# An eight-row product tile for the query product of the heads stage

### Which function is being tuned?

```python
kv = jnp.einsum('bhil,bhjl->bijhl', k_, v_)           # k_ and v_ are both ctx
y = irfft(rfft(kv, n=2*L) * rfft(ssm_kernel, n=2*L))[..., :L]
out = y + kv * D[None, None, None, :, None]
out = jnp.einsum('bijhl,bhil->bjhl', out, q_)         # q_ is x after the first norm
x = _layernorm(x + out); x = _layernorm(x + ffn(x))   # ffn: rounded activations, 512 -> 2048 -> 512
```

### What does the change do?

- `z` becomes eight rows ("segments") of 12 per batch row, of which eight columns are summed. The part of an "up" diagonal that runs past column 8 is written once more, by a new VectorE instruction of 144 products, to columns 0 to 2 of a neighbouring segment, and the overflow columns are not read. The "down" products go to segments of their own. Nothing has to be zeroed.
- The order on VectorE is turned: wrapped part, two "down" instructions, then (after the semaphore `z_wrapped`) the "up" one, which covers the columns beside the wrapped values and signals `z_done`.
- GpSimd adds up in three instructions instead of four: 512, 256 and 128 sums per partition.
- VectorE may refill `z` after `sum2_done` (the first of the sums) instead of `att_done`.
- In VectorE's step `mean_of_out` moves ahead of `scale_of_g`, and its waits to the front of the step.
- The sum of value blocks (`sum_blocks`) stays on VectorE.

```diff
-        z = sb("z", [P, 2, T, 4 * PLANE])
-        sum2 = sb("sum2", [P, T, 2 * PLANE])
-        sum1 = sb("sum1", [P, T, PLANE])
+        z = sb("z", [P, 2, T, SEGS * SEG])          # SEG = 12, SEGS = 8
+        sum2 = sb("sum2", [P, T, 4 * HD])
+        sum1 = sb("sum1", [P, T, 2 * HD])
...
+                def times_q_dn(head, tb):
...
                     if tb >= 2:
-                        dve.wait_ge(att_done, head.count(4, tb - 1))
+                        dve.wait_ge(sum2_done, head.count(4, tb - 1))
                     elif head.c >= 1:
-                        dve.wait_ge(att_done, head.back(1).count(4, tb + 3))
+                        dve.wait_ge(sum2_done, head.back(1).count(4, tb + 3))
...
+                    nc.vector.tensor_tensor(view(z[:, b, :, :], 6 * SEG, (SEGS * SEG, T), (-2 * SEG, 3), (1, 3)),
+                                            view(conv, 3 * HD + 5, (ROW64, T), (-7, 3), (1, 3)),
+                                            view(q, 5, (W2, T), (1, 3), (1, 3)), ALU.mult).then_inc(z_wrapped, 1)
+                    nc.vector.tensor_tensor(view(z[:, b, :, :], SEG, (SEGS * SEG, T), (2 * SEG, 3), (1, HD)),
+                                            view(conv, HD, (ROW64, T), (HD, 3), (1, HD)),
+                                            view(q, 1, (W2, T), (1, 3), (1, HD)), ALU.mult)
+                    nc.vector.tensor_tensor(view(z[:, b, :, :], 7 * SEG, (SEGS * SEG, T), (4, 2), (1, 4)),
+                                            view(conv, 4 * HD, (ROW64, T), (0, 2), (1, 4)),
+                                            view(q, 4, (W2, T), (4, 2), (1, 4)), ALU.mult)
+
+                def times_q_up(head, tb):
...
+                    dve.wait_ge(z_wrapped, head.count(4, tb + 1))
+                    nc.vector.tensor_tensor(view(z[:, b, :, :], 0, (SEGS * SEG, T), (2 * SEG + 1, 4), (1, HD)),
+                                            view(conv, 0, (ROW64, T), (HD, 4), (1, HD)),
+                                            view(q, 0, (2 * HD, T), (0, 4), (1, HD)), ALU.mult).then_inc(z_done, 1)
...
                 def body(n):          # VectorE
-                    if h1.exists():
-                        times_q_dn(h1, 3)
-                    if h3.exists():
-                        scale_of_g(h3)
-                    if n.exists():
-                        times_q_up(n, 0)
-                        times_q_dn(n, 0)
-                    if n.back(-1).exists():
-                        products_first(n.back(-1))
                     if n.back(5).exists():
                         dve.wait_ge(o_steps, n.back(5).count(3, 2))
...
-                    if n.back(-1).exists():
-                        products(n.back(-1))
+                    if h1.exists():
+                        times_q_up(h1, 3)
                     if n.back(5).exists():
                         mean_of_out(n.back(5))
+                    if h3.exists():
+                        scale_of_g(h3)
+                    if n.exists():
+                        times_q_dn(n, 0)
+                        times_q_up(n, 0)
+                    if n.back(-1).exists():
+                        products_first(n.back(-1))
+                        products(n.back(-1))
...
                 def add_up(head, tb):  # GpSimd
-                    nc.gpsimd.tensor_tensor(sum2[:, :, :], z[:, b, :, 0:half], z[:, b, :, half:2 * half], ALU.add).then_inc(sum2_done, 1)
+                    nc.gpsimd.tensor_tensor(sum2[:, :, :].rearrange("p t (s j) -> p t s j", j=HD),
+                                            view(z[:, b, :, :], 0, (SEGS * SEG, T), (SEG, half), (1, HD)),
+                                            view(z[:, b, :, :], half * SEG, (SEGS * SEG, T), (SEG, half), (1, HD)), ALU.add).then_inc(sum2_done, 1)
...
-                    nc.gpsimd.tensor_tensor(sum1[:, :, :], sum2[:, :, 0:PLANE], sum2[:, :, PLANE:half], ALU.add).then_inc(sum1_done, 1)
+                    nc.gpsimd.tensor_tensor(sum1[:, :, :], sum2[:, :, 0:2 * HD], sum2[:, :, 2 * HD:4 * HD], ALU.add).then_inc(sum1_done, 1)
...
-                    nc.gpsimd.tensor_tensor(sum1[:, :, DN:DN + 3], sum1[:, :, DN:DN + 3], sum1[:, :, HD:HD + 3], ALU.add).then_inc(sum1_more, 1)
-                    pool.wait_ge(sum1_more, head.count(4, tb + 1))
```

More of the change, by code:

```diff
@@ L1157, in heads_block @@
 def heads_block(nc, w, early, dram):
-    PLANE = 20
-    DN = 12
+    SEG = 12
+    SEGS = 8
     FAR = 4
@@ L1231, in heads_block @@
         conv_full = early["conv_full"]
-        z_zeroed = sem("z_zeroed")
+        g_floor = sem("g_floor")
         eps_made = sem("eps_made")
@@ L1239, in heads_block @@
         sum1_done = sem("sum1_done")
-        sum1_more = sem("sum1_more")
+        z_wrapped = sem("z_wrapped")
         att_done = sem("att_done")
@@ L1618, in sum_blocks @@
                     nc.vector.tensor_tensor(kv_sum[:, head.buf, :, :], kv[head.buf][:, 0:T, :], kv[head.buf][:, T:2 * T, :], ALU.add).then_inc(kv_summed, 1)
-                def times_q_up(head, tb):
+                def times_q_dn(head, tb):
                     b = tb % 2
@@ L1624, in times_q_up @@
                         dve.wait_ge(qx_done, head.count(1, 1))
-                    if head.c == 0 and tb < 2:
-                        dve.wait_ge(z_zeroed, 1 + 2 * tb)
                     if tb >= 2:
-                        dve.wait_ge(att_done, head.count(4, tb - 1))
+                        dve.wait_ge(sum2_done, head.count(4, tb - 1))
                     elif head.c >= 1:
-                        dve.wait_ge(att_done, head.back(1).count(4, tb + 3))
+                        dve.wait_ge(sum2_done, head.back(1).count(4, tb + 3))
                     conv = conv_bank[b][:, :, :]
@@ L1686, in step @@
                         dve.wait_ge(hq_steps, head.count(4, j))
+                    if head.c == 0:
+                        dve.wait_ge(g_floor, 1)
                     dve.wait_ge(g_maxed, head.count(4, 4))
@@ L1740, in body @@
                     if n.exists():
-                        times_q_up(n, 1)
+                        times_q_dn(n, 1)
                     if h1.exists():
@@ L1744, in body @@
                     if n.exists():
-                        times_q_dn(n, 1)
+                        times_q_up(n, 1)
                     if h2.exists():
@@ L1748, in body @@
                     if n.exists():
-                        times_q_up(n, 2)
+                        times_q_dn(n, 2)
                     if h2.exists():
@@ L1752, in body @@
                     if n.exists():
-                        times_q_dn(n, 2)
+                        times_q_up(n, 2)
                     if h1.exists():
@@ L1762, in body @@
                     if n.exists():
-                        times_q_up(n, 3)
+                        times_q_dn(n, 3)
                 steps(dve, body)
@@ L1771, in add_up @@
                     b = tb % 2
-                    half = 2 * PLANE
+                    half = SEGS // 2
                     pool.wait_ge(z_done, head.count(4, tb + 1))
-                    nc.gpsimd.tensor_tensor(sum2[:, :, :], z[:, b, :, 0:half], z[:, b, :, half:2 * half], ALU.add).then_inc(sum2_done, 1)
+                    nc.gpsimd.tensor_tensor(sum2[:, :, :].rearrange("p t (s j) -> p t s j", j=HD),
+                                            view(z[:, b, :, :], 0, (SEGS * SEG, T), (SEG, half), (1, HD)),
+                                            view(z[:, b, :, :], half * SEG, (SEGS * SEG, T), (SEG, half), (1, HD)), ALU.add).then_inc(sum2_done, 1)
                     pool.wait_ge(sum2_done, head.count(4, tb + 1))
-                    nc.gpsimd.tensor_tensor(sum1[:, :, :], sum2[:, :, 0:PLANE], sum2[:, :, PLANE:half], ALU.add).then_inc(sum1_done, 1)
+                    nc.gpsimd.tensor_tensor(sum1[:, :, :], sum2[:, :, 0:2 * HD], sum2[:, :, 2 * HD:4 * HD], ALU.add).then_inc(sum1_done, 1)
                     pool.wait_ge(sum1_done, head.count(4, tb + 1))
-                    nc.gpsimd.tensor_tensor(sum1[:, :, DN:DN + 3], sum1[:, :, DN:DN + 3], sum1[:, :, HD:HD + 3], ALU.add).then_inc(sum1_more, 1)
-                    pool.wait_ge(sum1_more, head.count(4, tb + 1))
                     if tb == 0 and head.c >= 2:
                         pool.wait_ge(att_back, head.back(2).count(1, 1))
-                    nc.gpsimd.tensor_tensor(att[:, head.buf, tb, :].rearrange("p (t j) -> p t j", j=HD), sum1[:, :, DN:PLANE], sum1[:, :, 0:HD],
+                    nc.gpsimd.tensor_tensor(att[:, head.buf, tb, :].rearrange("p (t j) -> p t j", j=HD), sum1[:, :, HD:2 * HD], sum1[:, :, 0:HD],
                                             ALU.add).then_inc(att_done, 1)
@@ L1806, in rstd_of_out @@
                     nc.gpsimd.tensor_tensor(o_shift[:, :], o_shift[:, :], o_rstd[:, :], ALU.mult).then_inc(o_shifted, 1)
-                for b in range(2):
-                    nc.gpsimd.memset(z[:, b, :, :], 0.0).then_inc(z_zeroed, 1)
-                nc.gpsimd.memset(g_max[:, 4:5], EPS).then_inc(z_zeroed, 1)
```

(1 more changed line is left out.)

### What does the profiler show before the change?

How to read it: one execution, slowest core, us unless ns; L and a number is a source line. 1 busy time by engine, 2 the same in 40 slices (tenths; PEclk the granted TensorE clock), 3 DMA queues, 4 the chain that set the end, 5 groups by cost and what they waited for, 6 DMA issues and landing times.

```text
span 1025.3 us, 14148 instructions
## 1 busy us (share of the span) xinstructions
PE 960.8 (94%) x4299; PEld 556.5 (54%) x4299; DVE 806.4 (79%) x1539; ACT 588.7 (57%) x719; POOL 565.5 (55%) x889
## 2 busy tenths in 40 slices
PE   3999999999999999948899999999999999999984
PEld 2545555544455554326566666666666666666641
DVE  7877995687554755757999898989898898989872
ACT  5755644202566558302666667666666666666674
POOL 5411410122000001439989898989888889898971
PEclk9999999999999999979999999999999999999998
DMA  9323655365476679542455656564646464646343
GB/s 321 64 64 118 188 161 167 117 210 158 166 252 211 219 249 312 161 167 85 124 145 123 161 118 165 115 165 115 167 111 169 112 171 117 162 124 152 78 73 82
DMA packets 186920, 157.24 MB, mean 153 GB/s; under 512 B 100500, under 2 KB 141496, under 8 KB 184824
## 3 DMA queue, kind: packets, MB, share of 16 engines
q1 hardware_dynamic: 186872, 156.65, 54.5%
HBM read 101.88 MB, written 33.77 MB: 132 GB/s over the span
## 4 chain that ended last, share of the span: by engine, by line
POOL 38%; DVE 7%; issue 6%; PE 3%; ACT 1%; POOLq 1%; DMA 0%; DVEq 0%; ACTq 0%
POOL sum L1774 15%; POOL sum L1776 9%; POOL att L1783 5%; POOL sum L1779 3%; DVE kv L1146 2%; POOL a_rstd L1793 1%; POOL o_rstd L1804 1%; PE conv_bank L1368 1%; DVE z L1644 1%; DVE block_diag L1146 1%; PE hq_bank L1437 1%; POOL a_shift L1795 1%; POOL a_rstd L1790 1%; POOL o_shift L1806 1%; POOL o_rstd L1801 0%
## 5 line engine op out<-in xcount | busy, mean ns | idle before, releaser
L1774 POOL TENSOR_TENSOR sum<-z 128x640 f32<-128x640 f32 x128 | 198.9, 1554 | 2.0 <-DVE z L1647 2.0
L817 DVE SCALAR_TENSOR_TENSOR conv_all<-u,taps,conv_all 128x1024 f32<-128x1024 f32 x92 | 122.4, 1331 | 90.1 <-ACT conv_all L689 88.3
L1368 PE MATMUL conv_bank<-block_diag 128*128 128x288 f32 x508 | 139.0, 413 | 5.8 <-DVE z L1647 3.5
L1368 PE MATMUL conv_bank<-kv,block_diag 128*128 128x288 f32 x512 | 138.7, 409 | 4.4 <-ACT conv_bank L1516 2.9
L1635 DVE TENSOR_TENSOR z<-conv_bank,qx 128x512 f32<-128x512 f32 x128 | 87.9, 686 | 50.6 <-POOL att L1783 39.0
L1437 PE MATMUL hq_bank<-x_lo,hq_t 128*128 128x512 f16 x512 | 122.0, 383 | 4.0 <-DMA hq_t<-hq_int 4.0
L681 ACT ACTIVATE u<-slot_bank,bias,unscale 128x1024 f32<-128x1024 f32 x46 | 55.4, 1204 | 108.6 <-PE slot_bank L515 82.2
L1776 POOL TENSOR_TENSOR sum<-sum 128x320 f32<-128x320 f32 x128 | 111.4, 871 | 10.0
L552 PE MATMUL slot_bank<-wout_t,y 128*128 128x512 f32 x256 | 112.2, 595 | 2.1 <-DVE res L837 2.1
L1368 PEld LDWEIGHTS conv_bank<-block_diag 128*128 128x128 f32 x508 | 94.2, 192 | 36.7 <-DVE z L1647 10.5
L1368 PEld LDWEIGHTS conv_bank<-kv,block_diag 128*128 128x128 f32 x512 | 93.5, 190 | 34.8 <-DVE z L1647 7.7
(11 more groups left out here) (175 smaller groups left out, 1727.4 us busy)
## 6 DMA issues: line engine op xcount, KB each, us to landing
block_diag<-in_ctx_turned SPq DMA_DIRECT2D x32, 512.0 KB, 3.8
x_quad<-in_w_t SPq DMA_DIRECT2D x10, 1024.0 KB, 8.2
v_scratch<-conv_all SPq DMA_DIRECT2D x16, 512.0 KB, 3.4
c_scratch<-v_tok SPq DMA_DIRECT2D x8, 1024.0 KB, 5.2
y<-c_scratch SPq DMA_DIRECT2D x8, 1024.0 KB, 5.0
res<-in_x SPq DMA_DIRECT2D x32, 256.0 KB, 3.0
x_scratch<-res SPq DMA_DIRECT2D x32, 256.0 KB, 3.2
block_diag<-ssm_scratch SPq DMA_DIRECT2D x32, 256.0 KB, 4.7
```

Of the source, the lines that this page charges most:

```text
L817: ins = nc.vector.scalar_tensor_tensor(out=acc, in0=(u_first[kind] if n < 3 else u)[:, t0 + tap:t0 + tap + T // 2, :].rearrange("p t b -> ...
L1368: last = nc.tensor.matmul(view(conv_bank[tb % 2][:, hh, :], 0, (ROW64, T // 2), (1, PAIRS)), toep[:, head.buf, window * P:(window + 1) * P ...
L1774: nc.gpsimd.tensor_tensor(sum2[:, :, :], z[:, b, :, 0:half], z[:, b, :, half:2 * half], ALU.add).then_inc(sum2_done, 1)
```

### What were the times without the change?

| what | value |
|---|---|
| time, median of 3 runs (range) | 1030.93 us (1029.99 to 1033.91) |
| the profiled execution's own time, and its span | 1027.13 us, 1025.3 us |
| heads stage, one head per step | about 16.85 us (GpSimd's `o_rstd` L1801 starts at 706.31, 723.17 and 756.92 us) |
| busy in 700 to 800 us: TensorE, VectorE, GpSimd, ScalarE | 99.5%, 89.4%, 88.4%, 68.5% |
| the chain of work that ended last, 700 to 760 us | GpSimd's sums at L1774 33%, L1776 19%, L1783 8%, L1779 6% |
| VectorE idle just before L1635, whole stage | 50.6 us, of which 39.0 us ended by GpSimd's L1783 |
| TensorE, from 800.21 to 816.97 us (one head) | 16.76 us from start to start, of which about 0.25 us is the wait at 811.69 us and its slower first matmul |

### What was expected?

The prediction took TensorE's matmuls, about 16.5 of a head's 16.85 us, as the bound. It took 29 steps times about 0.18 us, given as 5.5 us, off 1030.9 us: 1025.5 us, range 1018.5 to 1033.

### What happened to the run time?

Faster: a run takes 1.1% less time than it did.

| | before | after |
|---|---|---|
| time, median (range) | 1032.42 us (1029.99 to 1035.0) | 1021.52 us (1020.79 to 1022.18) |
| ratio of the times, 95% interval | | 0.9894 [0.9865, 0.9923] |
| the profiled execution's own time, and its span | 1027.13 us, 1025.3 us | 1021.34 us, 1019.3 us |
| one head in the steady part (27 steps) | 16.82 us | 16.57 us |

What follows compares the result with a forecast made beforehand.

Steps and rivals of the forecast that it cites:

- TensorE's matmuls cap the gain: Heads stage: matmuls back to back need about 16.5 of 16.85 us, so at most about 0.35 us per head returns.
- The chain of waits: Heads stage: through GpSimd's sums; VectorE stands 1.20 us per head for att, TensorE then about 0.25 us for z.
- GpSimd becomes 3.1 us per head shorter and leaves the path: GpSimd's sums: 1.28 and 0.74 us, the 304 ns step gone; about 0.78 us less per block, 3.1 per head.
- The linear fit: GpSimd's sums: one sum costs 2.13 ns beyond a fixed 190 ns, from 1554 ns for 640 and 871 for 320.
- VectorE pays 0.9 to 1.0 us per head and is level with TensorE: VectorE in the heads: one more 144-element product per block makes it about 16.0 us, with gaps 16.4 to 16.6.
- The wait on the wrapped product: VectorE in each block: the wrapped product is two instructions ahead of the wait on it, so that wait costs nothing.
- 16.6 to 16.7 us per head, 5.5 us in all: Heads stage: expected head time after the change; 29 times about 0.18 us saved, given as 5.5 us.
- The base: Whole kernel before the change: 1030.9 us, the time from which the forecast gain was taken.
- The slower way: Heads stage: full VectorE becomes the bound, 17.1 us per head, 1038 us; chance of slower by over 0.5%: 0.14.

### Why was the prediction right, and where it was short?

The main cause: before the change GpSimd and VectorE waited for each other in turn, once per head, in a ring of 16.82 us (VectorE for the sum att, GpSimd for the mean `o_mv`), while TensorE needs 16.5 us; the change shortens the ring until TensorE's matmuls run almost without a gap, at 16.57 us. That is 6.5 us of the 10.9 us by which the median fell, from 1032.42 to 1021.52 us; another 2.6 us came back while the heads stage fills. Shown by one part alone: with only the release of z moved from the last to the first of GpSimd's sums, all sums as large as before, the kernel took 1022.9 us against 1033.95 (the kernel before in thirteen executions of that batch), at 16.56 us per head; with only the new tile and smaller sums it took 1024.42 us, at 16.57 us per head; the whole change has 16.57 us per head.

- **TensorE's matmuls cap the gain at about 0.35 us per head, some 10 us in all: right for a head, not for the kernel.** The shortest steady head of any kernel was 16.515 us, with TensorE busy 100%; the cap was 0.30 us per head, 8.1 us over 27 steps, and the change took 0.245 us of it. The kernel gained 10.9 us, more than that cap, since part of the gain lies outside of the steady heads.
- **The chain of waits: one half seen.** The prediction had VectorE waiting 1.20 us per head for att, and expected that wait to go; it went. It left out the other half, GpSimd's wait of about 0.8 us per head for VectorE's `o_mv`, and gave the move of `mean_of_out` no term. That move alone, with all else as before, took the steady head from 16.82 to 16.70 us on average.
- **GpSimd becomes 3.1 us per head shorter and leaves the path: right.** The first sum takes 1275 ns (1.28 us forecast), the second 0.74 us where nothing meets it (828 ns in the mean), GpSimd's busy share fell from 88.4% to 73.2%, and from 700 to 760 us the chain that ended last has only TensorE in it. By the means, the instructions of a block became 0.71 us shorter, and with a gap of 0.07 us fewer that is the 0.78 us forecast. The linear fit, 190 ns and 2.13 ns per sum, held. The Trainium skill, "GPSIMD Engine Reference", section "Elementwise — side-by-side cycle accounting", gives about 2.6 cycles per element; at the 1.2 GHz that its example there uses, that makes an estimate of 2.17 ns. The trace agrees with its 2.13 ns.
- **VectorE pays 0.9 to 1.0 us per head and is level with TensorE: right.** The product of 144 elements takes 301 ns, VectorE is busy 96.5% of 16.57 us, which is 16.0 us as forecast. With a second such product per block the steady head was 17.25 us; less 4 x 0.22 us, that puts VectorE's own head at about 16.4 us, hardly below TensorE's. The wait on the wrapped product cost nothing, as forecast: VectorE stood 0.0 us ahead of the product behind it.
- **16.6 to 16.7 us per head, 5.5 us in all: a little too cautious.** It was 16.57 us, 6.5 us over 27 steady steps (the forecast took 29 steps, and 29 x 0.18 is 5.2 us, not 5.5). The forecast left 0.1 to 0.2 us of the gap to TensorE's 16.5 us open; 0.06 us of it stayed.
- **The missing term: the sum counted only steady heads.** While the heads stage fills, TensorE is not yet the bound, and GpSimd is the fullest engine: from 480 to 520 us it was busy 36.74 us of 40. With the new tile and its smaller sums the fill went from about 57.5 to 54.9 us. That is 2.6 us that stood nowhere in the sum, though the busy row by slices of the kernel before showed GpSimd at 90% or more there and TensorE at 80% or more. The last 1.8 us of the 10.9 (1.1 ahead of the heads, 0.7 at the end) lie within what single executions differ by.
- **The base, and some luck.** The sum started from 1030.9 us, the median of three executions; with a fourth it was 1032.42 us. That base, 1.5 us too low, hid part of the miss: 1025.5 us was 4.0 us above the 1021.5 us measured, inside the range, while the gain of 10.9 us was twice the 5.4 us forecast. The profiled execution (span 1025.3 us) was a short one too: three others of the same kernel had 1030.1 to 1031.0 us.
- **The slower way, VectorE as the bound with conflicts with GpSimd: not taken, but real.** With the old tile and only the order on VectorE changed, its sum of value blocks started 0.2 us behind GpSimd's 640-element sum in every steady head and took 1.98 us instead of 0.75; most heads took 16.76 us and the kernel 1029.51 us. One instruction earlier it took 0.75 us, the head 16.515 us, and the kernel 1022.94 us.

### What carries over to other kernels?

When two engines are each 88 to 90% busy and the head is longer than either's work, look for a ring between them, and for the wait that ends later than it has to: releasing a buffer after its last reader instead of after the last result (one semaphore, no work saved) was worth as much per steady head as smaller sums here. Count fill and drain as stages of their own, with their own bound. Profile the kernel before more than once where the change is worth about 1%: four profiles of it here spread over 5.7 us. Before adding instructions to an engine that is 96% busy, look at more than its time: in the changed kernel four more of 0.22 us per head cost 0.68 us per head and another 4 to 5 us at each restart of the loop.

### What did the runs show of the hardware?

- A VectorE addition with two operands in SBUF and a GpSimd one held each other up: started 0.19 us behind a GpSimd sum of 1.55 us, the 0.75 us instruction took 1.98 us; started within 0.02 us of GpSimd's 0.45 us sum, it took 0.75 us and the sum 1.07 us. VectorE's products of 512 elements that read PSUM beside SBUF took 673 to 688 ns whether GpSimd was 73% or 91% busy.
- One more instruction per block in VectorE's loop of four heads (267 recorded instructions per pass instead of 251) brought stalls of about 1.5 and 2.9 us at each of four restarts of the loop and 20 more packets (0.16 MB) of instructions; the kernel without it has none of either.
- With the same code ahead of them, the heads stage began between 457.2 and 462.0 us in nine profiled executions of these kernels.
